# A two-layer graph kernel: one packed table word for each merge turn, and fixed product places with tile-by-tile additions in the last 26 turns

## The chip, the cores and the metric

The kernel runs on one core of a Trainium2 chip. Five engines work beside each other: TensorE (PE in the profile, its weight loads PEld), VectorE (DVE), ScalarE (ACT), GpSimd (POOL) and SyncE (SP). Each has a queue, the sequencer, that reads its instructions in order; the register instructions and branches of a queue are shown as PEldq, DVEq, POOLq and so on, and are not counted as busy. The metric is the time of the device in microseconds (us), lower is better. The kernel before was timed three times: 1838.95, 1840.35 and 1842.72 us, median 1840.35.

## The reference, cut to what matters

There are N = 100,000 nodes with 32 features and E = 50,000 edges sorted by destination. `W1` is 96x64, `W2` is 64x32.

```python
h = max(layernorm(x), 0)
# layer 0: a message for every edge, the largest one for every destination
v = relu(concat(h[src], h[dst], edge_attr) @ W1 + b1) @ W2 + b2
x = x + max(segment_max(v, dst), h)
# layer 1: the mean over the edges of a node of its sources' normalized rows
h = max(layernorm(x), 0)
x = x + segment_sum(h[src], dst) / max(deg, 1)
```

## The kernel before, in words

Edges lie in C = 392 chunks of 128, and J = 49 groups of NB = 8 chunks. Nodes lie in 196 tiles of 512 (128 partitions x 4 nodes x 32 features = 128 columns, `TW`). The rows of all nodes stay in the on-chip tile `nodes`.

The work has four stages. First DVE and PE make tables from the sorted destinations, while POOL gathers `x` rows of the destinations (8 gathers for each of 49 groups, line 497, into `edges`). Second, DVE and ACT normalize all nodes and ACT writes them out as `x_and_last_edge`. Third, for each group, POOL gathers source rows (into `nodes`), and DVE, ACT and PE compute messages and running maxima; SP writes these. Fourth, for each group, POOL gathers the running maximum of each edge's source (lines 539 to 544, into `xs`); DVE and ACT make the value of each edge from it (`edge_values`, line 881) and split it into three bf16 parts, and the sums of the last layer are made in *merge turns*.

A merge turn is the subject of the change. Chunks and node tiles are both sorted, so their merge is a list of steps (chunk, tile); the list has 592 steps, M = 74 turns of 8. Turn i of PE (`sum_turn`, line 1138) does its steps in two halves f of HALF = 4. For one step PE forms the 128-column sum of a tile by 12 products (4 nodes of a partition x 3 bf16 parts) of the chunk's rows with a 0/1 matrix `pick`, which DVE makes with four `tensor_scalar` instructions a half (line 686). Half f writes one PSUM bank `sum_ps[f]` of 4 x 128 columns, a window that begins at the first tile of the half: PE zeroes the whole bank with one product with zeros (line 1144), and each step adds at its place in that window, as two steps of a half can share a tile. DVE then adds the whole window to `nodes` with one 128x512 addition (line 861).

Which chunk and which place a step has is known only at run time. DVE writes them to a table `steps` of 18 words a turn, WORDS = 18: eight chunk offsets, eight places, two first tiles (lines 613 to 624). In each turn PE reads eight chunk words and eight place words from it by two loads into registers (`step_words`, line 302, TENSOR_LOAD in the profile), and DVE reads the two first tiles by one load.

In the first 48 turns the turns run inside the fourth stage, DVE's part between the instructions of `edge_values` (turn i needs `parts_ready` of group i). The last 26 turns, 48 to 73, have no group beside them: PE runs them in the loop of line 1161 and DVE in the loop of line 924. SP stores finished tiles of `nodes` to `out`, two pieces of 256 KB a turn, waiting on the semaphore `added`.

POOL's gathers of a group follow a wait: for the landing of the group before last (lines 504, 511), or that DVE has read the rows of three groups before (line 542). That wait is carried by a semaphore increment of `pool_held`, which nobody reads.

Of the kernel before, what the change touches and what calls it, by code (L numbers as in the profile page):

```python
# [8 lines left out]
I32 = mybir.dt.int32  # L9
ALU = mybir.AluOpType  # L10
# [3 lines left out]
P = 128  # L14
# [3 lines left out]
NB = 8  # L18
GE = NB * P
H4 = 4  # L20
TILE = H4 * P
SHIFT = 9
HALF = 4
# [10 lines left out]
def gnn_kernel(nc, x, src, dst, edge_attr, W1, b1, W2, b2, out):  # L34
# [7 lines left out]
    N, D = x.shape  # L42
    E = src.shape[0]
    IN, HID = W1.shape
    J = -(-E // GE)
    C = J * NB
# [15 lines left out]
    TW = H4 * D  # L62
    NONE = C * P
    DFIRST = 40
    RING = 3
    assert D == Q and IN == 3 * D and HID == 2 * D and TAIL % NB == 0 and 0 < TP < P and J % 2 == 1
    assert NT == TG * J and N < OUTSIDE - TILE and E <= (C - 1) * P and 0 < LASTP < P and (N % H4) == 0
    assert 32 <= FULL and J < M and J <= P and STEPS <= 2 * 512 and STEPS % 2 == 0 and DFIRST < J

    x_aug = nc.dram_tensor("x_and_last_edge", (N, D + 1), F32, kind="Internal").ap()  # L70
    y_dram = nc.dram_tensor("x_plus_h", (N, D), F32, kind="Internal").ap()
# [5 lines left out]
    with ExitStack() as ctx:  # L77
        def sb(name, shape, dt=F32):
            return ctx.enter_context(nc.sbuf_tensor(name, shape, dt))
# [30 lines left out]
        parts = edges[:, :].bitcast(BF16)  # L110
# [25 lines left out]
        top = [C * D]  # L136
# [31 lines left out]
        at = tiny[:, 72:72 + 2 * SB].rearrange("p (w j) -> p w j", w=2)  # L168
# [100 lines left out]
        def cols(v, at, n):  # L269
            return v[:, at:at + n] if isinstance(at, int) else v[:, bass.ds(at, n)]  # L270
# [25 lines left out]
        g_c = g_dram.rearrange("(j k p) -> j p k", p=P, k=NB)  # L296
        masks_g = masks.rearrange("w (j q) e -> w j q e", q=4)

        def step_words(eng, i, at, n, top_value):
            row = steps[0:1, :, :].rearrange("a m w -> a (m w)")  # L300
            row = row[:, i * WORDS + at:i * WORDS + at + n] if isinstance(i, int) else row[:, bass.ds(i * WORDS + at, n)]
            _, v = nc.values_load_multi_w_load_instructions(
                row, engines=(eng.engine,), min_val=0, max_val=top_value,
                skip_runtime_bounds_check_because="the table was clamped to these bounds")
            return v

        def pairs(eng, turn, turns=TURNS):
            turn(0, SLOTS)
# [5 lines left out]
        def _(sp):  # L314
# [154 lines left out]
                    sp.dma_start(tiles_of(o_t, j), node_tiles(j)).then_inc(out_stored, 16)  # L469

            with sp.Fori(0, TURNS - 1) as i:
                sp.wait_ge(added, i * 2 + (J + 1) * 2)
                store(i * 2)
                store(i * 2 + 1)
            sp.wait_ge(added, M * 2)
            store(J - 1)
            sp.wait_ge(out_stored, 16 * (J + 1))

# [1 line left out]
        def _(pool):  # L480
# [20 lines left out]
            def rows_of_dst(j):  # L501
                u, i = j % SLOTS, j // SLOTS
                if j > 1:
                    pool.wait_ge(gathered[u], 16 * NB * i)
                    pool.sem_inc(pool_held, 1)
                gather(lambda k: x_dst[:, j * NB + k, :], x, idx_dst, j, gathered[u])

            def rows_of_src(j):
                u, i = j % SLOTS, j // SLOTS
                if j > 1:  # L510
                    pool.wait_ge(gathered1[u], 16 * NB * i)
                    pool.sem_inc(pool_held, 1)
# [4 lines left out]
            pool.sem_inc(pool_held, 1)  # L517
            rows_of_dst(0)
            pool.wait_ge(idx_in, 32)
            pool.sem_inc(pool_held, 1)  # L520
            for j in range(1, DFIRST):
                rows_of_dst(j)

# [15 lines left out]
            for j in range(J):  # L539
                r, i = j % RING, j // RING  # L540
                if j >= RING:
                    pool.wait_ge(best_ready, j - RING + 1)
                pool.sem_inc(pool_held, 1)
                gather(lambda k: rows2[r][:, k, :], cand_dram, idx, j, gathered2[r])

        @block.vector
        def _(dve):
            chain = [0]

            def link(ins):  # L550
                chain[0] += 1
                ins.then_inc(prep, 1)
                dve.wait_ge(prep, chain[0])
# [59 lines left out]
            words = steps[0:1, :, :]  # L613
            t_row = before.rearrange("p j c -> p (j c)")[0:1, 0:STEPS]
            link(dve.tensor_scalar(t_row, t_b[0:1, :], float(TW), None, ALU.mult))
            dve.tensor_scalar(words[:, :, CHUNKS:CHUNKS + NB], a_b[0:1, :].rearrange("a (m r) -> a m r", r=NB),
                              float(3 * D), None, ALU.mult)
            t8 = t_row.rearrange("a (m r) -> a m r", r=NB)
            for f in range(2):
                first = t8[:, :, f * HALF:f * HALF + 1]  # L620
                dve.tensor_copy(words[:, :, FIRST + f:FIRST + f + 1], first)
                ins = dve.tensor_tensor(words[:, :, PLACE + f * HALF:PLACE + (f + 1) * HALF],
                                        t8[:, :, f * HALF:(f + 1) * HALF], first.to_broadcast([1, M, HALF]), ALU.subtract)
            ins.then_inc(table_ready, 1)
# [59 lines left out]
            def picks(i, f, table, done):  # L684
                for q in range(HALF):
                    ins = dve.tensor_scalar(pick[:, f, q, :], node_of[:, :], cols(table, i * NB + (f * HALF + q), 1),  # L686
                                            None, ALU.is_equal)
                ins.then_inc(done[f], 1)
# [165 lines left out]
                dve.wait_ge(cand_out[u], 16 * (TURNS - u))  # L854
            dve.wait_ge(y_in, 16 * YEARLY)

            def add_sums(t, f, where):
                dve.wait_ge(sum_ready[f], t + 1)
                used(dve, added, t * 2 + f)
                v = cols(nodes, where[f], HALF * TW)  # L860
                dve.tensor_tensor(v, v, sum_ps[f][:, :], ALU.add).then_inc(added, 1)  # L861

            def sum_turn(i):
                where = None
                if not (isinstance(i, int) and i == 0):
                    where = step_words(dve, i - 1, FIRST, 2, (NT - 1) * TW)
                for f in range(2):
                    if where is not None:
                        add_sums(i - 1, f, where)
                    picks(i, f, rel, pick2_ready)  # L870
                    yield

            def third_part(j):
# [50 lines left out]
            with dve.Fori(J - 1, M) as i:  # L924
                for _ in sum_turn(i):
                    pass
            where = step_words(dve, M - 1, FIRST, 2, (NT - 1) * TW)
            for f in range(2):
                add_sums(M - 1, f, where)

        @block.scalar
        def _(act):
# [128 lines left out]
        def _(pe):  # L1061
# [73 lines left out]
                second_phase(j)  # L1135


            def sum_turn(i, fresh):
                chunks = step_words(pe, i, CHUNKS, NB, (C - 1) * 3 * D)
                places = step_words(pe, i, PLACE, NB, (HALF - 1) * TW)  # L1140
                for f in range(2):
                    if not (isinstance(i, int) and i == 0):
                        pe.wait_ge(added, i * 2 + (f - 1))
                    pe.matmul(sum_ps[f][:, :].rearrange("p (q n) -> p q n", n=P), zeros[:, :],  # L1144
                              zeros[:, :].unsqueeze(1).to_broadcast([1, HALF * TW // P, P]), start=True, stop=False)
                    if f == 0 and fresh:
                        pe.wait_ge(parts_ready, i + 1)
                    pe.wait_ge(pick2_ready[f], i + 1)
                    for q in range(HALF):
                        n = f * HALF + q  # L1150
                        rows = [cols(parts, chunks[n] + w * D, D) for w in range(3)]
                        for h in range(H4):
                            for w in range(3):
                                ins = pe.matmul(sum_ps[f][:, bass.ds(places[n] + h * D, D)], pick[:, f, q, h * P:(h + 1) * P],  # L1154
                                                rows[w], start=False, stop=(q, h, w) == (HALF - 1, H4 - 1, 2))
                    ins.then_inc(sum_ready[f], 1)

            sum_turn(0, True)
            with pe.Fori(1, J) as i:
                sum_turn(i, True)  # L1160
            with pe.Fori(J, M) as i:
                sum_turn(i, False)


_INS = ['x', 'src', 'dst', 'edge_attr_32', 'L0_gnn_W1', 'L0_gnn_b1', 'L0_gnn_W2', 'L0_gnn_b2']
# [17 lines left out]
```

## Time and profile before

| What | Value |
|---|---|
| median of three runs | 1840.35 us |
| profiled execution: its time, its span | 1842.05 us, 1839.8 us |
| PE busy, DVE busy, POOL busy | 1016.5 (55%), 1193.5 (65%), 1161.3 (63%) us |
| POOL's gathers (line 497) | 3 x 392, mean 0.97 to 0.995 us each |
| TensorE clock granted over the span | 0.625 of full speed, 0.50 in the fourth stage |
| last gather begins | 1556.06 us |

Times in rows are from the span's start. The profiled execution takes 2.25 us more than its span, and is itself 1.7 us above the median. A row of the chain of waits says when the piece began, how long it held the chain, and what it was; "issue" in it is time for which the profile shows no wait, which includes a queue at work on register instructions. A row on one line of the program gives an instruction's count, shortest, median and longest duration in ns, and the first and last start.

### The profile page before, as it was taken

What the parts mean: (1) busy time and instruction counts of PE and PEld (TensorE: products, weight loads), DVE (VectorE), ACT (ScalarE), POOL (GpSimd) and SP (SyncE); (2) the same over time, 40 slices, a digit from 0 to 9 for tenths busy, and PEclk for the clock granted to TensorE, in tenths of its full rate; (3) what the DMA queues carried; (4) which work ended last, traced back from release to release, by engine and by line L of the source; (5) the groups of instructions that cost most, each with busy time, mean ns of one, the idle gap of its engine ahead of it and who ended that gap; (6) DMA issues with size and microseconds to landing.
All of it is one profiled execution on the core that took longest, in us unless ns stands there. A gap on an engine that the chain in (4) does not pass through costs nothing.

```text
span 1839.8 us, 34321 instructions
## 1 busy us (share of the span) xinstructions
PE 1016.5 (55%) x8754; PEld 699.4 (38%) x8755; DVE 1193.5 (65%) x3159; ACT 265.3 (14%) x639; POOL 1161.3 (63%) x1188
## 2 busy tenths in 40 slices
PE   4688860000333465555566446766666665666566
PEld 2333320000222344434444234555455554555454
DVE  8699988899333477677677557676766666433333
ACT  0000005532100121122222111111111111000000
POOL 7777777777777777777777377777777776000000
PEclk9999995555656567676766655555555555555555
DMA  4362008842333466566566652222222221011111
GB/s 48 90 179 52 14 13 208 213 108 56 58 70 59 85 112 118 105 117 118 108 122 108 117 114 47 56 47 56 47 47 56 47 55 37 23 54 49 57 46 51
DMA packets 471755, 145.65 MB, mean 79 GB/s; under 512 B 312665, under 2 KB 471483, under 8 KB 471728
## 3 DMA queue, kind: packets, MB, share of 16 engines
q1 hardware_dynamic: 399818, 111.69, 26.1%
q0 software_dynamic: 37632, 19.54, 8.2%
q10 hardware_dynamic: 34278, 14.16, 2.8%
q14 instruction: 22, 0.18, 0.0%
q8 instruction: 5, 0.08, 0.0%
HBM read 82.74 MB, written 62.53 MB: 79 GB/s over the span
## 4 chain that ended last, share of the span: by engine, by line
POOL 58%; issue 25%; PE 11%; DMA 5%; DVE 2%; ACT 0%; DVEq 0%; POOLq 0%; SPq 0%; ACTq 0%
POOL xs L497 21%; POOL edges L497 18%; POOL nodes L497 18%; PE bank L1154 8%; DMA edges<-in_x,edges 2%; PE bank L1144 2%; DMA nodes<-x_and_last_edge,idx 1%; DVE nodes L861 1%; DMA edges<-in_dst 1%; PE bank L1126 1%; DMA xs<-running_max,idx 0%; PE bank L1130 0%; ACT nodes L1022 0%; ACT nodes L1025 0%; DMA running_max<-nodes 0%
## 5 line engine op out<-in xcount | busy, mean ns | idle before, releaser
L497 POOL DMA_INDIRECT xs<-running_max,idx x392 | 388.8, 992 | 142.4 <-issue 119.2
L497 POOL DMA_INDIRECT edges<-in_x,edges x392 | 390.1, 995 | 126.5 <-issue 117.2
L497 POOL DMA_INDIRECT nodes<-x_and_last_edge,idx x392 | 380.4, 970 | 125.5 <-issue 123.1
L1154 PE MATMUL bank<-edges,pick 128*128 x7104 | 427.9, 195 | 44.1 <-DVE pick L686 43.4
L1154 PEld LDWEIGHTS bank<-edges,pick 128*128 128x128 bf16 x7104 | 379.4, 107 | 143.1 <-issue 110.3
L1126 PE MATMUL bank<-nodes,scr 128*128 128x256 f32 x588 | 246.5, 604 | 319.0 <-DVE nodes L789 319.0
L1126 PEld LDWEIGHTS bank<-nodes,scr 128*128 128x128 f32 x588 | 180.0, 316 | 382.8 <-issue 189.3
L1144 PE MATMUL bank<-zeros 1*128 1x512 bf16 x148 | 88.8, 600 | 245.9 <-issue 129.1
L861 DVE TENSOR_TENSOR nodes<-nodes,bank 128x512 f32 x148 | 101.0, 682 | 188.0 <-PE bank L1154 176.0
L686 DVE TENSOR_SCALAR pick<-node_of,edges 128x512 bf16<-128x512 f16 x592 | 174.4, 358 | 13.9 <-PE bank L1098 5.4
L1098 PE MATMUL bank<-pick,edges 128*128 128x512 bf16 x592 | 155.5, 387 | 36.4 <-DVE pick L686 34.3
L686 DVE TENSOR_SCALAR pick<-node_of,rel 128x512 bf16<-128x512 f16 x592 | 173.1, 354 | 0.0
L1130 PE MATMUL bank<-nodes,scr 128*128 128x256 f32 x196 | 66.7, 471 | 141.8 <-ACT nodes L1022 141.0
L767 DVE TENSOR_REDUCE st<-nodes 128x8 f32 (+1 forms) x49 | 20.6, 420 | 163.0 <-DMA nodes<-x_and_last_edge,idx 162.9
L889 DVE TENSOR_TENSOR scr<-xs,scr 128x256 f32<-128x256 f32 x49 | 21.0, 428 | 150.5 <-DMA xs<-running_max,idx 150.5
L1144 PEld LDWEIGHTS bank<-zeros 1*128 1x128 bf16 x148 | 14.6, 99 | 256.5 <-issue 132.3
L1098 PEld LDWEIGHTS bank<-pick,edges 128*128 (+1 forms) x592 | 56.3, 98 | 133.9 <-issue 90.7
L1130 PEld LDWEIGHTS bank<-nodes,scr 128*128 128x128 f32 x196 | 39.2, 222 | 171.9 <-ACT nodes L1022 166.4
L1014 ACT ACTIVATE nodes<-nodes 128x8 int32 (+1 forms) x49 | 10.5, 215 | 325.4 <-DMA nodes<-x_and_last_edge,idx 325.4
L802 DVE SCALAR_TENSOR_TENSOR carry<-carry,nodes 32x1 f32<-32x1 f32 x196 | 41.7, 213 | 11.3
L1025 ACT ACTIVATE nodes<-bank,b_sb 128x256 f32<-128x256 f32 x49 | 35.2, 719 | 73.0 <-PE bank L1130 73.0
L1045 ACT ACTIVATE edges<-scr 128x256 f32 (+1 forms) x49 | 20.4, 417 | 151.4 <-DVE scr L876 151.4
(145 smaller groups left out, 1044.3 us busy)
## 6 DMA issues: line engine op xcount, KB each, us to landing
x_h_gain_of_edge<-nodes SPq DMA_DIRECT2D x147, 128.0 KB, 3.0
scr<-x_h_gain_of_edge SPq DMA_DIRECT2D x49, 384.0 KB
x_and_last_edge<-scr ACTq DMA_DIRECT2D x48, 264.0 KB, 2.8
nodes<-segment_masks SPq DMA_DIRECT2D x98, 128.0 KB
nodes<-in_x SPq DMA_DIRECT2D x48, 256.0 KB
out<-nodes SPq DMA_DIRECT2D x48, 256.0 KB
x_plus_h<-nodes SPq DMA_DIRECT2D x39, 256.0 KB, 2.8
nodes<-x_plus_h SPq DMA_DIRECT2D x39, 256.0 KB, 3.3
```

What stands on the lines that cost most here:

```text
L497: pool.indirect_dma_start(rows(k), None, table, bass.IndirectOffsetOnAxis(ap=index[:, c:c + 1], axis=0)).then_inc(landed, 16)
L686: ins = dve.tensor_scalar(pick[:, f, q, :], node_of[:, :], cols(table, i * NB + (f * HALF + q), 1), None, ALU.is_equal)
L767: dve.tensor_reduce(both[:, 0], XS, AX_X, ALU.add)
L802: dve.scalar_tensor_tensor(to, carry[lanes, u:u + 1], pens[u][lanes, 1, EW - 1:EW], local[lanes, EW - 1:EW], ALU.add, ALU.max).then_inc(ca ...
L861: dve.tensor_tensor(v, v, sum_ps[f][:, :], ALU.add).then_inc(added, 1)
L889: dve.tensor_tensor(best, rows2[r], pk[u][:, :, 1], ALU.max).then_inc(best_ready, 1)
L1025: act.activation(msg.rearrange("p (i k) -> p k i", k=NB), msg_ps.rearrange("p (k i) -> p k i", k=NB), ACT.Identity, bias=b2_sb[:, 0:1]).th ...
L1098: ins = pe.matmul(t_ps[b][:, :], cols(mark, i * NB + (n - b * P), P), pick[:, f, q, :], start=begin and n == 0, stop=end and n == NB - 1)
L1126: ins = pe.matmul(hid_ps[:, w * EW:(w + 1) * EW], w1_sb[:, o, w, :], v, start=o == 0, stop=o == 2)
L1130: ins = pe.matmul(msg_ps, w2_sb[:, w, :], hid[:, w * EW:(w + 1) * EW], start=w == 0, stop=w == 1)
L1144: pe.matmul(sum_ps[f][:, :].rearrange("p (q n) -> p q n", n=P), zeros[:, :], zeros[:, :].unsqueeze(1).to_broadcast([1, HALF * TW // P, P]) ...
L1154: ins = pe.matmul(sum_ps[f][:, bass.ds(places[n] + h * D, D)], pick[:, f, q, h * P:(h + 1) * P], rows[w], start=False, stop=(q, h, w) == ( ...
```

## The change

There are three parts.

1. **One word a turn.** The table has one 32-bit word a turn: 9 bits of the first chunk and 3 bits for how far each of the seven other steps' chunks lies beyond it. Both PE and DVE load this one word, and work out chunk, tile and place with register instructions (`chunk_of`, `tile_of`, `place_of`). DVE builds the table in the first stage with shifts and ORs.
2. **The last 26 turns.** Turns 48 to 73 (`tile_turn`, `add_tiles`) don't use a window: step q of a half always writes columns 128 q of the bank, with a product that starts its sum, so the product with zeros is gone; DVE adds each of the four tiles by itself, one 128x128 addition each, and each waits for the one before. Turn 73 does only its first half. Turns 0 to 47 (`window_turn`, `add_window`) keep the window.
3. **Gathers.** The increments of `pool_held` ahead of gathers are gone, so that the first gather of a group carries the wait itself. Only the increment ahead of the first gather of source rows (line 528) stays.

```diff
-        CHUNKS, PLACE, FIRST, WORDS = 0, NB, 2 * NB, 2 * NB + 2
-        steps = sb("steps", [1, M, WORDS], I32)
+        steps = sb("steps", [1, M], I32)
...
-        def step_words(eng, i, at, n, top_value):
-            row = steps[0:1, :, :].rearrange("a m w -> a (m w)")
-            row = row[:, i * WORDS + at:i * WORDS + at + n] if isinstance(i, int) else row[:, bass.ds(i * WORDS + at, n)]
+        def step_word(eng, i):
+
+            row = steps[0:1, i:i + 1] if isinstance(i, int) else steps[0:1, bass.ds(i, 1)]
...
+        def more_of(word, n):
+            return word >> (FIELD + (n - 1) * BITS) & ((1 << BITS) - 1) if n else 0
+
+        def chunk_of(word, n):
+            first = word & ((1 << FIELD) - 1)
+            return (first + more_of(word, n) if n else first).with_bounds(min_val=0, max_val=C - 1)
+
+        def tile_of(word, i, n, top=NT - 1):
+            return (i * NB + n - chunk_of(word, n)).with_bounds(min_val=0, max_val=top)
+
+        def place_of(word, f, q):
+            n = f * HALF + q
+            return (more_of(word, f * HALF) - more_of(word, n) + q).with_bounds(min_val=0, max_val=HALF - 1) if q else 0
...
                 if j >= RING:
                     pool.wait_ge(best_ready, j - RING + 1)
-                pool.sem_inc(pool_held, 1)
                 gather(lambda k: rows2[r][:, k, :], cand_dram, idx, j, gathered2[r])
...
-            link(dve.tensor_scalar(t_row, t_b[0:1, :], float(TW), None, ALU.mult))
...
+            for n in range(1, NB):
+                link(dve.tensor_tensor(step_bits[:, :, 0] if n < NB - 1 else steps[:, :],
+                                       a_row[:, :, 0] if n == 1 else step_bits[:, :, 0], step_bits[:, :, n], ALU.bitwise_or))
...
+            def add_tiles(t, f, word):
+                dve.wait_ge(sum_ready[f], t + 1)
+                for q in range(HALF):
+                    dve.wait_ge(added, (t - (J - 1)) * NB + (DONE + f * HALF + q))
+                    v = cols(nodes, tile_of(word, t, f * HALF + q, NT) * TW, TW)
+                    dve.tensor_tensor(v, v, sum_ps[f][:, q * TW:(q + 1) * TW], ALU.add).then_inc(added, 1)
...
+            with dve.Fori(J, M - 1) as i:
+                for _ in sum_turn(i, add_tiles):
                     pass
...
+            def tile_turn(i, halves=2):
+                word = step_word(pe, i)
+                for f in range(halves):
...
+                        pe.wait_ge(added, (i - J) * NB + (DONE + (f + 1) * HALF))
...
+                    pe.wait_ge(pick2_ready[f], i + 1)
+                    for q in range(HALF):
+                        ins = pair(sum_ps[f][:, q * TW:(q + 1) * TW], f, q, chunk_rows(word, f * HALF + q), True, True)
+                    ins.then_inc(sum_ready[f], 1)
```

What this makes of PE's program in the loop of the last turns: `ISA` and `REGISTER_ALU` are register instructions of the queue, and `MATMUL` stands for a product with its weight load. Before, from the product with zeros to the end of the first step:

```order
L1144 MATMUL bank<-zeros 128x512 [waits added]
L1148 REGISTER_ALU
L1154 ISA [waits pick2_ready0]
L1154 MATMUL bank<-edges,pick 128x32
L1154 ISA
L1154 MATMUL bank<-edges,pick 128x32
L1154 ISA
L1154 MATMUL bank<-edges,pick 128x32
L1154 ISA
L1154 MATMUL bank<-edges,pick 128x32 x3
```

Now the first step and the beginning of the second:

```order
L1192 REGISTER_ALU [waits added]
L1160 REGISTER_ALU [waits pick2_ready0]
L1160 ISA
L1160 MATMUL bank<-edges,pick 128x32
L1160 ISA
L1160 MATMUL bank<-edges,pick 128x32
L1160 ISA
L1160 MATMUL bank<-edges,pick 128x32 x10
L1160 REGISTER_ALU x2
L1160 ISA
L1160 MATMUL bank<-edges,pick 128x32
```

Six register instructions a step (three before the first products, three more before three products each) have become five, and the ten last products of a step follow without one between them. In the first 48 turns a step that isn't the first of its half has nine now: two `REGISTER_ALU` and seven `ISA`.

On DVE, in the loop of the last turns, the first half of a turn before, from the load to the first two of the four instructions for `pick`:

```order
L302 TENSOR_LOAD steps
L31 REGISTER_ALU [waits sum_ready0]
L861 ISA [waits added]
L861 TENSOR_TENSOR nodes<-nodes,bank 128x512
L686 ISA
L686 TENSOR_SCALAR pick<-node_of,rel 128x512
L686 ISA
L686 TENSOR_SCALAR pick<-node_of,rel 128x512
```

And now, from the load to the second of the four additions:

```order
L304 TENSOR_LOAD steps
L877 ISA [waits sum_ready0]
L879 REGISTER_ALU [waits added]
L879 REGISTER_ALU
L879 ISA
L879 TENSOR_TENSOR nodes<-nodes,bank 128x128
L877 REGISTER_ALU
L879 ISA [waits added]
L879 REGISTER_ALU
L879 ISA
L879 TENSOR_TENSOR nodes<-nodes,bank 128x128
```

Behind the wait for the addition before stand three register instructions ahead of each further addition. The order of the instructions on POOL is the same but for the increments.

## Rows read from the trace of the kernel before

**Rows 1.** Page, section 4: the chain that ended last, by engine and line.

```profile
POOL 58%; issue 25%; PE 11%; DMA 5%; DVE 2%; ACT 0%; DVEq 0%; POOLq 0%; SPq 0%; ACTq 0%
```

**Rows 2.** Busy time by stretch: PE, PEld, DVE, ACT, POOL, then clock, DMA.

```profile
1049.00:1064.10 15.10, 0.00 (x0) 0.00 (x0) 0.42 (x1) 0.00 (x0) 11.31 (x12) 0.50 1.04 236
1049.00:1079.40 30.40, 4.13 (x62) 3.31 (x62) 9.09 (x28) 2.68 (x7) 23.05 (x24) 0.50 0.83 187
1049.00:1557.20 508.20, 320.77 (x4557) 250.50 (x4557) 339.00 (x994) 73.88 (x191) 388.81 (x392) 0.50 0.25 59
1556.00:1840.00 284.00, 183.35 (x2710) 144.23 (x2708) 100.40 (x287) 2.38 (x6) 1.04 (x1) 0.50 0.16 45
```

**Rows 3.** Waits of POOL: total us, times, longest.

```profile
POOL xs L497 <- issue: 119.2, 391, 0.3
```

**Rows 4.** Chain of waits between 1604 and 1626: start, us, what.

```profile
1604.93 0.60 PE bank L1144
1605.53 2.90 PE bank L1154 x48
...
1608.96 2.61 PE bank L1154 x48
...
1611.61 0.04 DVEq L31
...
1611.70 0.05 DVEq L861
...
1611.80 0.70 DVE nodes L861
1612.50 0.81 issue
...
1620.86 4.50 issue
```

**Rows 5.** Line 302, the table loads, in 1496:1502, 1611:1614, 1620:1626 and overall.

```profile
L302 PEldq TENSOR_LOAD <-steps x2: 1944/1944/1945, 1496.7 to 1498.8; - x2
L302 PEldq TENSOR_LOAD <-steps x2: 592/594/597, 1611.8 to 1612.6; - x2
L302 PEldq TENSOR_LOAD <-steps x2: 2231/2426/2620, 1620.2 to 1622.6; - x2
L302 DVEq TENSOR_LOAD <-steps x74: 523/529/776, 1083.3 to 1825.2; - x74
```

**Rows 6.** Register instructions, line 1154 in 1616.5:1619.8, line 686 in 1620.1:1622.

```profile
L1154 PEldq FUSED_REGOPS  x24: 46/46/60, 1616.6 to 1619.6; - x24
L686 DVEq FUSED_REGOPS  x4: 57/57/57, 1620.2 to 1620.6; - x4
```

**Rows 7.** Groups of instructions by line.

```profile
L861 DVE TENSOR_TENSOR nodes<-nodes,bank 128x512 f32 x148 | 101.0, 682 | 188.0 <-PE bank L1154 176.0 <-issue 10.8
L889 DVE TENSOR_TENSOR scr<-xs,scr 128x256 f32<-128x256 f32 x49 | 21.0, 428 | 150.5 <-DMA xs<-running_max,idx 150.5
```

**Rows 8.** DVE in order of time, 1554 to 1577, and the last addition.

```profile
1555.33 0.19 DVE L903 RECIPROCAL st<-st 128x8 f32<-128x8 f32 x1
1555.66 0.17 DVE L905 TENSOR_TENSOR st<-st,rdeg 128x8 f32<-128x8 f32 x1
...
1562.56 1.14 DVE L686 TENSOR_SCALAR pick<-node_of,rel 128x512 bf16<-128x512 f16 x4
...
1571.52 0.69 DVE L861 TENSOR_TENSOR nodes<-nodes,bank 128x512 f32 x1 [0.50 <-PE bank L1154]
...
1576.88 0.69 DVE L861 TENSOR_TENSOR nodes<-nodes,bank 128x512 f32 x1 [3.62 <-PE bank L1154]
...
1836.45 0.69 DVE L861 TENSOR_TENSOR nodes<-nodes,bank 128x512 f32 x1 [2.45 <-PE bank L1154]
```

**Rows 9.** Line 520, the wait for the second group's indices, and POOL behind it.

```profile
L520 POOLq EVENT_SEMAPHORE  x1: 17/17/17, 16.4 to 16.4; - x1
17.16 0.94 POOL L497 DMA_INDIRECT edges<-in_x,edges  x1 [3.81 <-DMA edges<-in_dst]
```

More of the change, by code:

```diff
@@ L297, in gnn_kernel @@
         masks_g = masks.rearrange("w (j q) e -> w j q e", q=4)
-        def step_words(eng, i, at, n, top_value):
-            row = steps[0:1, :, :].rearrange("a m w -> a (m w)")
-            row = row[:, i * WORDS + at:i * WORDS + at + n] if isinstance(i, int) else row[:, bass.ds(i * WORDS + at, n)]
+        def step_word(eng, i):
+            row = steps[0:1, i:i + 1] if isinstance(i, int) else steps[0:1, bass.ds(i, 1)]
             _, v = nc.values_load_multi_w_load_instructions(
-                row, engines=(eng.engine,), min_val=0, max_val=top_value,
-                skip_runtime_bounds_check_because="the table was clamped to these bounds")
-            return v
+                row, engines=(eng.engine,), min_val=0, max_val=(1 << FIELD + (NB - 1) * BITS) - 1,
+                skip_runtime_bounds_check_because="the word was packed from these fields")
+            return v[0]
+        def more_of(word, n):
[8 more added lines that the diff above has]
+            return (more_of(word, f * HALF) - more_of(word, n) + q).with_bounds(min_val=0, max_val=HALF - 1) if q else 0
         def pairs(eng, turn, turns=TURNS):
@@ L923, in _ @@
                 pass
-            with dve.Fori(J - 1, M) as i:
-                for _ in sum_turn(i):
-                    pass
-            where = step_words(dve, M - 1, FIRST, 2, (NT - 1) * TW)
-            for f in range(2):
-                add_sums(M - 1, f, where)
+            for _ in sum_turn(J - 1):
+                pass
+            with dve.Fori(J, M - 1) as i:
+                for _ in sum_turn(i, add_tiles):
+                    pass
+            for _ in sum_turn(M - 1, add_tiles, halves=1):
+                pass
+            add_tiles(M - 1, 0, step_word(dve, M - 1))
         @block.scalar
@@ L1135, in _, with pair, chunk_rows, window_turn @@
                 second_phase(j)
-            def sum_turn(i, fresh):
-                chunks = step_words(pe, i, CHUNKS, NB, (C - 1) * 3 * D)
-                places = step_words(pe, i, PLACE, NB, (HALF - 1) * TW)
+            def pair(into, f, q, rows, start, stop):
+                for h in range(H4):
+                    for w in range(3):
+                        ins = pe.matmul(into[:, h * D:(h + 1) * D], pick[:, f, q, h * P:(h + 1) * P],
+                                        rows[:, w * D:(w + 1) * D], start=start and w == 0,
+                                        stop=w == 2 and (start or (stop and h == H4 - 1)))
+                return ins
+            def chunk_rows(word, n):
+                return cols(parts, chunk_of(word, n) * (3 * D), 3 * D)
+            def window_turn(i):
+                word = step_word(pe, i)
                 for f in range(2):
@@ L1149, in sum_turn @@
                     for q in range(HALF):
[L1150 to L1155, printed above, removed]
-                    ins.then_inc(sum_ready[f], 1)
[L1158 to L1162, printed above, removed]
+                        into = cols(sum_ps[f], place_of(word, f, q) * TW, TW)
+                        ins = pair(into, f, q, chunk_rows(word, f * HALF + q), False, q == HALF - 1)
+                    ins.then_inc(sum_ready[f], 1)
+            def tile_turn(i, halves=2):
+                word = step_word(pe, i)
+                for f in range(halves):
+                    if isinstance(i, int) and i == J - 1:
+                        pe.wait_ge(added, DONE - 1 + f)
+                    else:
+                        pe.wait_ge(added, (i - J) * NB + (DONE + (f + 1) * HALF))
+                    if isinstance(i, int) and i == J - 1 and f == 0:
+                        pe.wait_ge(parts_ready, J)
+                    pe.wait_ge(pick2_ready[f], i + 1)
+                    for q in range(HALF):
+                        ins = pair(sum_ps[f][:, q * TW:(q + 1) * TW], f, q, chunk_rows(word, f * HALF + q), True, True)
+                    ins.then_inc(sum_ready[f], 1)
+            window_turn(0)
+            with pe.Fori(1, J - 1) as i:
+                window_turn(i)
+            tile_turn(J - 1)
+            with pe.Fori(J, M - 1) as i:
+                tile_turn(i)
+            tile_turn(M - 1, halves=1)
 _INS = ['x', 'src', 'dst', 'edge_attr_32', 'L0_gnn_W1', 'L0_gnn_b1', 'L0_gnn_W2', 'L0_gnn_b2']
```

50 lines of the change are left out of this document (23 added, 27 removed).

## The prediction

> **What bounds the kernel now.** I read the chain of waits first: POOL holds 58% of the span, "issue" 25%, PE 11% [rows 1]. So the span falls into two: up to the last gather the pace is POOL's, and behind it PE's. The table by stretch gives both. In the fourth stage's 508 us POOL does its 392 gathers, 10.37 us for a group of eight, and TensorE's clock is at 0.50, its lower level of 1.2 GHz [rows 2]. POOL never starves there: all 391 gaps are put down to issue, 0.30 us each and never longer [rows 3], at group boundaries as elsewhere. From 1556 to the end POOL is idle, PE busy for 65% and DVE for 35% of 284 us [rows 2]. There only the chain itself tells what sets a turn.
>
> In that tail the chain repeats every 20.4 us, two turns [rows 4]. From the product with zeros at 1604.93 to the end of the last product at 1611.57 are 6.64 us of work. Then an even turn loses 1.74 us (to 1613.31) and an odd one some 3.7 us more: "issue" is 0.81 us in the one place and 4.50 in the other [rows 4]. The loads of the table tell why. PE makes two, one after the other: 0.59 us each ahead of an even turn, 2.23 and 2.62 ahead of an odd one in the tail, 1.94 each in the stage before; DVE's 74 loads of two words take 0.53 in either turn [rows 5]. A turn's row is 72 bytes, so the eight-word reads of odd turns start 8 bytes off a multiple of 16. Even turn 8.37 us, odd 12.07, mean 10.2.
>
> The Trainium skill (Advanced Engine Details and Errata, SBUF Cachelines) says that reads which go from one 16-byte line to another are slower; the parity of 0.59 against 1.94 us agrees, and one 4-byte word can't straddle a line.
>
> And the products themselves: the 48 of a half take 2.6 to 2.9 us [rows 4], with 24 register instructions among them, the first at 1616.6 and the last at 1619.6 [rows 6]: (1619.6 - 1616.6) / 23 = 0.13 us a slot, though each is busy 0.046. 24 slots are 3.0 us, all of the half. PE's products are bound by its own queue's register instructions.
>
> **The change part by part.** The sum is made on the profiled execution, 1842.05 us with 2.25 us outside its span of 1839.8; it stands 1.7 us above the median of the runs.
>
> *Gathers, 0.* 140 waits leave their increment (47 + 47 + 46 groups). The queue of POOL runs ahead of the gathers: 12 of them fill the first 15.1 us and 24 the first 30.4 us of the stage [rows 2]; the gaps at group starts are no longer than the rest [rows 3]. So a wait that is long satisfied costs nothing now, and the 0.02 us of an increment are hidden. I take 0. The ends: if a gather with its own wait is looked at only when POOL has nothing left, each group start costs what a start from empty costs: wait over at 16.4, gather at 17.16 [rows 9], 0.77 us against the 0.30 of a gap, +0.47. 140 x 0.47 = +66 us. Below: one or two of POOL's few long issue gaps may fall away as its program is shorter, -4.
>
> *Table, 0.* DVE builds the table with some fifteen small instructions in place of six, about +3 us near 26 us of the span, where POOL gathers from the input alone. Nothing of POOL's waits for it.
>
> *First 48 turns, 0.* Each step that isn't first in its half has nine register instructions now and the first five: 32 a half at 0.13 for ISA and 0.09 for the plain ones (two of DVE's in 0.22 us between the end of the products and the addition, [rows 4], so 0.09 to 0.13): 3.7 us a half, 7.4 a turn, +1.4 for branch, one load and zeros: 8.8 us, where it was 8.4 and 12.07. Below POOL's 10.37, so it is hidden; turn 47 ends PE's part about where it did, near 1571. If 16 plain instructions cost 0.13 each, 9.4 us, still hidden. Cover is gone only above 10.37.
>
> *Last 26 turns.* PE: 20 or 21 register instructions a half, of which 12 ISA: 4 x (3 x 0.125 + 2 x 0.09) = 2.2 us, up to 2.9 if the ten products in a row hold the queue as long as three register instructions do now. Zeros product gone. The edge of a turn was 1.74 us with two short loads; less one load and what goes with it (1612.6 - 1611.8, [rows 5]) it is 1.0, and I take 1.2 with the new instructions ahead of the first products. A PE turn is 2 x 2.2 + 1.2 = 5.6, at most 7.0 us. The odd turns' extra 3.7 us go.
>
> DVE then: now one 128x512 addition, 0.69 us. A 128x256 one takes 0.428 [rows 7], so 256 columns cost 0.26 and 128 columns come to 0.29. But each waits for the one before and has three register instructions behind the wait. Between products and addition two such with their wait take 0.22 us (1611.58 to 1611.80) [rows 4]; one costs 0.14 from the end of the reciprocal at 1555.52 to 1555.66 [rows 8]; four in a row stand 0.13 apart [rows 6]. Three: 0.33 to 0.40, I take 0.38. So a further tile costs 0.67 us, a half's four 0.29 + 3 x 0.67 = 2.3 us (the first's instructions run while the `pick` instructions before it do). With four `pick` instructions, 1.14 us [rows 8], a half is 3.45. At the edge the queue must branch, load a word (0.52) and do four register instructions, 1.9 us, with 1.4 of work left on DVE to cover: +0.5. DVE's turn: 2 x 3.45 + 0.5 = 7.4, I take 7.45.
>
> So the bound moves from PE to DVE. The mutual waits allow it: from `pick` of half 1, PE does half 1 (2.4), edge (1.2), half 0 (2.4), then DVE a turn: 13.5 us for two turns, under 14.9. So 10.2 becomes 7.45.
>
> The Trainium skill (VectorE: DVE Perf Modes, the section on the errata of SBUF-source operations) speaks against this change: every instruction pays a fixed cost, so tile at 512 or more. Its formula (N + 151) / 0.96 GHz gives 0.69 us for 512, as row and rule agree, and 0.29 for 128. By fixed costs alone the four additions cost 1.16 us and not 0.69.
>
> *Sum.* The last addition of turn 47 begins at 1571.52, PE's half just done [rows 8]. PE's edge ends near 1572.5, its first half 2.4 us later: the first addition of turn 48 at 1574.9 instead of 1576.88 [rows 8]. Turn 72's first: 1574.9 + 24 x 7.45 = 1753.7. Then half 0 and `pick` 3.45, half 1 2.3, load and register instructions 0.75, turn 73's four tiles 2.3: 1762.5. Behind the last addition (ends 1837.14, [rows 8]) stand 2.66 us of storing: 1765.1. That is 74.7 us less than 1839.8, so 1842.05 - 74.7 = 1767.4; I state 1767.
>
> **The rivals.**
>
> *A: waits between additions are free.* DVE's additions then cost 0.29 each, its turn 2 x (1.16 + 1.14) + 0.5 = 5.1, and PE's 5.6 to 7.0 is the bound, 6.3. 25 x (7.45 - 6.3) = 29 us less: 1738. For it: a dependent pair without register instructions between starts within 0.04 us. Against: with one between, 0.14 [rows 8].
>
> The Trainium skill (VectorE: DVE Perf Modes, The DRAIN you can't avoid) has a rule that a semaphore after each of eight copies costs nothing extra; it would give rival A's 1738. The reciprocal's 0.14 us speaks against it here.
>
> *B: POOL's queue stops at each gather that waits.* +66 us as above: 1767 + 66 = 1833. For it: one start from empty, 0.77 us [rows 9]. Against: no row; the wait is long over when POOL gets there.
>
> *C, slower: the same place, dearer.* The wait is read only once the gather before has ended, and the whole 0.77 to 0.8 us comes on top of the 0.30 gap. 140 x 0.8 = 112 us: 1767 + 112 = 1879. It decides from 75 / 140 = 0.53 us a group start. Against it: a start from empty (0.77) already holds what a gap (0.30) holds.
>
> *D: DVE's queue is dearer.* The addresses take more arithmetic than the rows show, 0.55 for 0.38: six such gaps in a turn, +1.0 us, 8.5: +25 us, 1792.
>
> The clock is no rival: six and a half us of products without a pause left it at 0.50 [rows 2], and a faster array would not speed up a queue.
>
> **How the numbers follow.** Forecast 75%, with its own range 1752 to 1784 (DVE's turn 6.9 to 8.1), A 10%, B 5%, C 4%, D 6%. The range of 1743 to 1794 takes in the forecast's own, D and the upper part of A, and leaves B, C and the rest of A, under 2 in 10. A difference of over 0.2%, 3.7 us, can be told from none here. Faster: all but C and some of what I don't see: 0.94. Within 0.2%: 0.01, slower 0.05.
>
> **What would show it.** Right: gaps of POOL still 0.30 us and its last gather near 1556; PE's loads one a turn, about 0.5 to 0.6 us whatever the parity; no product with zeros behind turn 47; in the tail DVE without long waits and turns 7.4 us apart; additions of 128x128 at 0.29 us, 0.67 apart. A shows as PE without pauses and 6.3 us. B and C show as gaps of 0.8 or 1.1 us at every eighth gather. Wrong altogether: turns in the stage of POOL over 10.37 us, so that POOL waits for `best_ready`.

## The result, and the profile after

The changed kernel takes 1755.97 us (median of 4 runs, 1753.60 to 1756.91), the kernel before 1839.65 us (4 runs, 1838.69 to 1842.72): a ratio of 0.954, 95% interval 0.9524 to 0.9557. The forecast was 1767 us in a range of 1743 to 1794. The profiled execution of the changed kernel took 1756.74 us, its span is 1754.9 us.

The chain of waits of the changed kernel by engine, from the page. It answers to [rows 1]: PE's 11% have become 3%, and DVE with its queue has 8%.

```profile
POOL 64%; issue 23%; DVE 5%; DVEq 3%; PE 3%; DMA 1%; ACT 0%; POOLq 0%; SPq 0%; ACTq 0%
```

Busy time by stretch (PE, PEld, DVE, ACT, POOL, then clock, DMA share, GB/s), which answers to [rows 2]:

```profile
1049.00:1557.20 508.20, 349.47 (x4588) 255.94 (x4589) 345.35 (x999) 74.40 (x192) 384.77 (x392) 0.50 0.25 59
1556.00:1755.00 199.00, 140.73 (x2579) 119.87 (x2577) 118.89 (x432) 1.97 (x5) 0.00 (x0) 0.50 0.22 65
```

The stage of the gathers is as long as before. The tail has gone from 284 to 199 us, and TensorE's clock is 0.50 in it, as it was. That PE is busy for 71% of these 199 us and DVE for 60% doesn't say which of them bounds the tail. The waits do. The first row is POOL's over the whole span ([rows 3]), the others are those between 1575 and 1750 us (total, times, longest):

```profile
POOL xs L513 <- issue: 119.2, 391, 0.3
...
PE bank L1160 <- DVE nodes L879: 26.1, 26, 1.4
PE bank L1160 <- DVE pick L697: 22.5, 23, 1.2
...
DVE nodes L879 <- DVE nodes L879: 58.1, 148, 0.8
DVE nodes L879 <- issue: 10.5, 23, 0.5
DVE nodes L879 <- PE bank L1160: 0.8, 1, 0.8
```

PE's products pause twice a turn, 1 us each, and both pauses are put down to DVE. Not all of that is waiting: the run with additions at fixed columns, below, has pauses of 0.86 and 0.17 us in a turn where PE has nothing to wait for, so about 1 us of the 2 is the work of PE's own queue. DVE waits for PE once in the whole stretch. What it waits for is itself: an addition for the addition before. DVE in order of time shows how, in one turn of the tail (start, us, what, and the idle time ahead of it):

```profile
1643.36 0.29 DVE L879 TENSOR_TENSOR nodes<-nodes,bank 128x128 f32 x1 [0.45 <-issue]
1644.02 0.29 DVE L879 TENSOR_TENSOR nodes<-nodes,bank 128x128 f32 x1 [0.38 <-DVE nodes L879]
1644.68 0.29 DVE L879 TENSOR_TENSOR nodes<-nodes,bank 128x128 f32 x1 [0.37 <-DVE nodes L879]
1645.33 0.29 DVE L879 TENSOR_TENSOR nodes<-nodes,bank 128x128 f32 x1 [0.36 <-DVE nodes L879]
1645.54 1.14 DVE L697 TENSOR_SCALAR pick<-node_of,rel 128x512 bf16<-128x512 f16 x4
1646.59 0.28 DVE L879 TENSOR_TENSOR nodes<-nodes,bank 128x128 f32 x1
1647.36 0.29 DVE L879 TENSOR_TENSOR nodes<-nodes,bank 128x128 f32 x1 [0.49 <-DVE nodes L879]
1648.01 0.29 DVE L879 TENSOR_TENSOR nodes<-nodes,bank 128x128 f32 x1 [0.36 <-DVE nodes L879]
1648.65 0.29 DVE L879 TENSOR_TENSOR nodes<-nodes,bank 128x128 f32 x1 [0.36 <-DVE nodes L879]
1648.86 1.13 DVE L697 TENSOR_SCALAR pick<-node_of,rel 128x512 bf16<-128x512 f16 x4
1650.44 0.29 DVE L879 TENSOR_TENSOR nodes<-nodes,bank 128x128 f32 x1 [0.45 <-issue]
```

Additions of 0.29 us stand 0.65 to 0.67 apart, 0.77 in one place. The four `pick` instructions take 1.14. At a turn's edge 0.45 us is lost to issue, the queue's load and register instructions. The next turn's first addition starts at 1650.44, 7.08 us later. From the first addition of turn 48 at 1572.08 to that of turn 72 at 1742.25 there are 24 turns of 7.09 us; in the kernel before, a turn was 8.37 or 12.07.

Table loads of the changed kernel (min, median, max in ns), against [rows 5]:

```profile
L304 PEldq TENSOR_LOAD <-steps x74: 296/302/492, 1041.6 to 1745.0; - x74
L304 DVEq TENSOR_LOAD <-steps x74: 300/304/555, 1080.9 to 1748.0; - x74
```

And a turn of the first 48, beside the gathers, from the chain of waits of the changed kernel (start, us, what):

```profile
1559.45 0.60 PE bank L1173
1560.05 0.57 PE bank L1160 x12
1560.62 0.17 issue
1560.80 0.88 PE bank L1160 x12
1561.68 0.32 issue
1561.99 0.88 PE bank L1160 x12
1562.88 0.33 issue
```

A step of twelve products takes 0.88 us and is followed by 0.3 us of the queue's own work. With its nine register instructions a step is 1.2 us, and the turn is some 9.5 us.

### The profile page after: what moved, and what is told of

Same layout as the page of the kernel before. It is cut to its first block, busy times and chain, and to the rows that moved or that the text cites. A ratio compares the mean times of both kernels' runs of the same rounds, so it can differ in the third digit from the quotient of the medians.

```text
span 1754.9 us, 35406 instructions
## 1 busy us (share of the span) xinstructions
PE 1002.0 (57%) x8654; PEld 680.5 (39%) x8655; DVE 1221.2 (70%) x3317; ACT 264.8 (15%) x639; POOL 1158.3 (66%) x1188
## 4 chain that ended last, share of the span: by engine, by line
POOL 64%; issue 23%; DVE 5%; DVEq 3%; PE 3%; DMA 1%; ACT 0%; POOLq 0%; SPq 0%; ACTq 0%
POOL edges L513 22%; POOL xs L513 21%; POOL nodes L513 20%; DVE nodes L879 3%; DVEq L879 2%; DVE pick L697 2%; PE bank L1145 1%; PE bank L1160 1%; DMA edges<-in_dst 1%; PE bank L1149 0%; DVEq L697 0%; DMA nodes<-x_and_last_edge,idx 0%; DMA xs<-running_max,idx 0%; ACT nodes L1041 0%; DVE nodes L800 0%
## 5 line engine op out<-in xcount | busy, mean ns | idle before, releaser
L1160 PE MATMUL bank<-edges,pick 128*128 x7056 | 440.0, 194 | 169.8 <-DVE pick L697 75.9
L513 POOL DMA_INDIRECT xs<-running_max,idx x392 | 385.7, 984 | 142.9 <-issue 119.2
L1160 PEld LDWEIGHTS bank<-edges,pick 128*128 128x128 bf16 x7056 | 365.7, 106 | 277.6 <-issue 243.1
L879 DVE TENSOR_TENSOR nodes<-nodes,bank 128x128 f32 x204 | 58.6, 287 | 73.2 <-DVE nodes L879 60.2
L1173 PE MATMUL bank<-zeros 1*128 1x512 bf16 x96 | 57.6, 600 | 46.9 <-DVE nodes L872 31.6
L872 DVE TENSOR_TENSOR nodes<-nodes,bank 128x512 f32 x96 | 65.5, 682 | 11.8 <-issue 5.7
```

The lines of the kernel that those rows point to most:

```text
L513: pool.indirect_dma_start(rows(k), None, table, bass.IndirectOffsetOnAxis(ap=index[:, c:c + 1], axis=0)).then_inc(landed, 16)
L879: dve.tensor_tensor(v, v, sum_ps[f][:, q * TW:(q + 1) * TW], ALU.add).then_inc(added, 1)
L1160: ins = pe.matmul(into[:, h * D:(h + 1) * D], pick[:, f, q, h * P:(h + 1) * P], rows[:, w * D:(w + 1) * D], start=start and w == 0, stop=w ...
```

## The experiments

The theory: the tail is DVE's, and DVE's pace is set by the register instructions that stand between two additions, behind a wait. Of what was gained, one part comes from the loads of the table, one from the fixed places. Its rivals are that PE's queue would be the bound anyway, that the wait itself is what costs, and that the increments of POOL matter. The experiments were made in two groups: the kernel before took 1840.80 us beside the increments, the padded rows, the windows to the end and `pick` between the additions, and 1840.55 us beside the other three, and each ratio is against its own.

**The increments alone.** The kernel before, without the increments of `pool_held` ahead of gathers, all but the one of line 528 (145 of 146 are gone, which the expectation counts as 143 of 144). One of the places:

```
                 if j > 1:
                     pool.wait_ge(gathered[u], 16 * NB * i)
-                    pool.sem_inc(pool_held, 1)
```

> The kernel before with the third part of the change alone: 143 of the 144 increments ahead of gathers gone, the gathers carry their waits. Theory 1 (the waits are over long before POOL gets there, and the 4 us by which the changed kernel's last gather comes earlier are spread between executions): 1839 us, within 3 us of the kernel before; gaps of POOL 0.30 us at group starts. Theory 2 (the increments cost 0.02 us each on POOL, hidden nowhere): 2 to 4 us less, 1836, with a gather stage of 505 us instead of 508. Rival B of the prediction: +66 us, gaps of 0.8 us at every eighth gather.

1837.55 us (12 runs) against 1840.80 (17 runs), ratio 0.9987 (0.9975 to 0.9999). POOL's gaps in the last stage are those of [rows 3] to the digit: 119.2 us, 391 of them, the longest 0.3. The part is worth 0 to 5 us, about what executions differ by, and a small share of the 84 at most; the time lies between the two theories, 1839 and 1836, so whether it is worth 3 us or none stays open. B and C are out: a gather that carries a wait which is long over leaves no gap of POOL's longer than it was.

**The alignment alone.** The kernel before, two words more in each row, so that every row starts on a multiple of 16 bytes:

```
-        CHUNKS, PLACE, FIRST, WORDS = 0, NB, 2 * NB, 2 * NB + 2
+        CHUNKS, PLACE, FIRST, WORDS = 0, NB, 2 * NB, 2 * NB + 4
```

> The kernel before with one number changed: a row of the table has 20 words instead of 18, so that every turn's two loads of eight words begin at a multiple of 16 bytes. Theory 1 (it is the start of a load off a multiple of 16 bytes that costs): all 148 loads of PE take 0.59 us, odd turns of the tail fall from 12.07 to 8.37 us, 13 x 3.7 = 48 us less, 1791 us; the stage of the gathers stays, as POOL sets it. Theory 2 (every second turn is slow for another reason, such as the fetch of PE's loop body): odd turns stay at 12.07 us, 1839 us.

1791.79 us (4 runs), ratio 0.974 (0.9723 to 0.9757). All of PE's loads are short now, and every turn of the tail takes 8.39 us:

```profile
L302 PEldq TENSOR_LOAD <-steps x148: 586/592/790, 1039.1 to 1778.7; - x148
L302 DVEq TENSOR_LOAD <-steps x74: 523/526/781, 1081.7 to 1778.7; - x74
```

So 49 of the changed kernel's 84 us were to be had by eight bytes of padding.

**What kind of misalignment.** The kernel before with rows of 19 words, whose loads start 0, 12, 8 and 4 bytes past a multiple of 16 in turn:

```
-        CHUNKS, PLACE, FIRST, WORDS = 0, NB, 2 * NB, 2 * NB + 2
+        CHUNKS, PLACE, FIRST, WORDS = 0, NB, 2 * NB, 2 * NB + 3
```

> The kernel before with table rows of 19 words (76 bytes), so that the loads start 0, 12, 8 and 4 bytes past a multiple of 16 in turn. If what costs is a start off a multiple of 16: PE's eight-word loads take 0.59 us in one turn of four and about 2 to 2.6 in the other three; the mean of PE's turn in the tail is (8.4 + 3 x 12.1) / 4 = 11.2 us in place of 10.2, the time about 1840 + 26 = 1866 us (1855 to 1875). If what costs is only an odd multiple of 8 bytes (or a start in the second half of a line): 0.59 in two turns of four, 1840 us. DVE's loads of two words take 0.52 us at offsets 0, 8 and 4, and show by the offset of 12 what a load costs that goes over a multiple of 16: 0.52 if only the start counts, over 1 us if the crossing does.

1873.52 us (a single run). Loads of two turns in the tail, then all 74 of DVE's:

```profile
L302 PEldq TENSOR_LOAD <-steps x2: 2122/2336/2550, 1603.0 to 1605.3; - x2
L302 DVEq TENSOR_LOAD <-steps x1: 524/524/524, 1603.9 to 1603.9; - x1
...
L302 PEldq TENSOR_LOAD <-steps x2: 592/594/597, 1626.8 to 1627.5; - x2
...
L302 DVEq TENSOR_LOAD <-steps x74: 520/525/777, 1086.9 to 1856.8; - x74
```

PE's two loads are short in one turn of four and long in three, and the turns go 8.4, 12, 12, 12 us. All three starts off a multiple of 16 make an eight-word load long. The time is 33 us longer than that of the kernel before, where 26 were expected: with three long turns in four the turns beside the gathers come to 10.55 us on average, over POOL's 10.37, so they fall behind, and the first addition of turn 48 comes at 1588.5 us and not at 1576.9. DVE's two-word loads take 0.52 to 0.54 at all four offsets but their first, the one of 12 included, where the two words lie on both sides of a multiple. So a crossing as such doesn't cost in a load of two words; what does is a load of eight words that starts between two multiples. Why, no run shows.

**The word, and windows to the end.** The changed kernel with the window turn (zeros, places from the word, one 512-column addition) in all turns. Turn 73 does only its half 0, as in the changed kernel:

```
-            with dve.Fori(J, M - 1) as i:
-                for _ in sum_turn(i, add_tiles):
+            with dve.Fori(J - 1, M - 1) as i:
+                for _ in sum_turn(i):
                     pass
...
             with pe.Fori(J, M - 1) as i:
-                tile_turn(i)
+                window_turn(i, False)
```

> The changed kernel with the first and third part only: one packed word a turn, but windows, the product with zeros and one addition of 512 columns a half in all turns; turn 73 still does its first half only. Theory 1 (PE's queue is the bound at 0.12 us a register instruction): nine of them a step instead of six make a half 4.2 us, a turn 9.5 us as the changed kernel shows it beside the gathers, and the last 25.5 turns take 242 us instead of 266: 1816 us with the gathers of before, 1812 with those of the changed kernel. Theory 2 (the register instructions of window turns are hidden beside the products, as I had priced them at 8.8 us a turn): 1798 us.

1809.00 us (4 runs), ratio 0.9822 (0.9802 to 0.9841). The fixed places with their tile additions are worth 1809 - 1756 = 53 us. The other 1841 - 1809 = 32 are not the word's alone. Against the profiled execution of the kernel before, the 24 turns from 48 on give 24 x (10.19 - 9.38) = 19 us and the half turn that is dropped at the end some 6; the rest lies ahead of turn 48, where this execution's gathers happened to end 9 us earlier. Every turn of its tail takes 9.38 us. Its chain:

```profile
1695.52 0.60 PE bank L1171
1696.12 0.43 PE bank L1158 x12
1696.55 0.15 issue
1696.70 0.88 PE bank L1158 x12
1697.58 0.33 issue
```

Against the padded rows' 8.39 us that is 1.0 us a turn more: the word saves 2 x 0.59 - 0.30 = 0.88 us of loads, so its arithmetic, by this difference, costs 1.0 + 0.88, some 1.9 us a turn.

**`pick` between the additions.** The changed kernel with DVE's instructions in another order in turns 49 to 72, nothing else:

```
+                for q in range(HALF):
+                    dve.wait_ge(added, (t - (J - 1)) * NB + (DONE + f * HALF + q))
+                    v = cols(nodes, tile_of(word, t, f * HALF + q, NT) * TW, TW)
+                    dve.tensor_tensor(v, v, sum_ps[f][:, q * TW:(q + 1) * TW], ALU.add).then_inc(added, 1)
+                    ins = dve.tensor_scalar(pick[:, f, q, :], node_of[:, :], cols(rel, i * NB + (f * HALF + q), 1),
+                                            None, ALU.is_equal)
```

> The changed kernel with the four pick instructions of a half put between its four additions in turns 49 to 72, so that the wait for an addition and its register instructions run while a pick instruction is at work. Theory 1 (DVE is the bound of the tail, 7.09 us a turn, and 0.37 us ahead of each further addition is the queue alone): DVE's half falls from 3.5 to 2.3 us, its turn to 5.0, and PE becomes the bound with two halves of 2.3 and an edge of 1.25: 5.9 us a turn. 24 x 1.2 = 28 us less than the changed kernel: 1728 us. Theory 2 (PE is the bound of the tail already): a turn stays at 7.09 us, 1756.

1732.06 us (4 runs), ratio 0.941 (0.9388 to 0.9433): 24 us better than the changed kernel, with the same instructions; 28 were expected. DVE in order of time, PE's first products of a turn, and the waits between 1575 and 1725 us:

```profile
1640.55 0.29 DVE L887 TENSOR_TENSOR nodes<-nodes,bank 128x128 f32 x1
1640.75 0.35 DVE L888 TENSOR_SCALAR pick<-node_of,rel 128x512 bf16<-128x512 f16 x1
1641.21 0.29 DVE L887 TENSOR_TENSOR nodes<-nodes,bank 128x128 f32 x1
...
1642.27 2.60 PE L1175 MATMUL bank<-edges,pick 128*128 x48 [0.86 <-DVE nodes L887]
...
PE bank L1175 <- DVE nodes L887: 20.2, 23, 0.9
...
DVE nodes L887 <- PE bank L1175: 18.4, 22, 0.9
```

The additions stand as far apart as before, 0.66 us, but the `pick` instructions now lie between them. The turn is 6.16 us, and DVE now waits for PE once a turn, 0.8 us. PE's pause of 0.86 us looks like a wait for DVE, but the next run has the same pause where nothing holds PE: it is the edge of PE's turn, the branch, the load and the register instructions ahead of the first product. So PE is the bound now, and DVE was the bound before, by what stood in its queue, not by its work.

**Additions at fixed columns.** The changed kernel with the waits of the additions kept and the arithmetic of their addresses gone, and with it DVE's load of the word in the tail (left out: to which tile a sum goes):

```
-                    v = cols(nodes, tile_of(word, t, f * HALF + q, NT) * TW, TW)
+                    v = nodes[:, (NT - HALF + q) * TW:(NT - HALF + q + 1) * TW]
```

> The changed kernel with the additions of the last 26 turns at four fixed columns (left out: which tile the sums go to). Their order and their waits on each other are kept; what goes is the table load and the arithmetic of the addresses, three of the four register instructions between two additions. Theory (the register instructions behind a wait are the price, not the wait): the spacing of two additions falls from 0.65 to about 0.35 us (0.30 to 0.45), DVE's turn to about 5, and PE's own, 5.9 to 6.2 us, becomes the bound: 25 x (7.09 - 6.0) = 27 us less than 1756, 1729 us (1724 to 1736). Rival (the wait itself costs the 0.37 us): the spacing stays at 0.6 or more, and the time falls only by the load and the edge, to 1745 to 1756 us.

1732.05 us (4 runs), ratio 0.9398 (0.937 to 0.9426). DVE in order of time, PE's first products of a turn, and the waits between 1575 and 1725:

```profile
1642.68 1.25 DVE L879 TENSOR_TENSOR nodes<-nodes,bank 128x128 f32<-128x128 f32 x4 [1.13 <-PE bank L1160]
1643.85 1.13 DVE L697 TENSOR_SCALAR pick<-node_of,rel 128x512 bf16<-128x512 f16 x4
1645.33 1.25 DVE L879 TENSOR_TENSOR nodes<-nodes,bank 128x128 f32<-128x128 f32 x4 [0.35 <-PE bank L1160]
...
1646.07 2.60 PE L1160 MATMUL bank<-edges,pick 128*128 x48 [0.86 <-DVE nodes L879]
...
PE bank L1160 <- DVE nodes L879: 20.7, 24, 0.9
...
DVE nodes L879 <- PE bank L1160: 37.9, 49, 1.3
```

Four additions take 1.25 us from the first start to the last end: 0.32 apart, each still waiting for the one before. One register instruction still stands ahead of each wait and runs while the addition before is at work. So from the end of an addition to the start of the next are 0.03 us with the wait alone, and the three register instructions behind the wait add 0.33. DVE waits for PE twice a turn, and the turn is 6.13 us. That is PE's own pace: the profile puts PE's pause of 0.86 us down to an addition, but the products from 1646.07 on need only the additions of the half that begins at 1642.68, which end at 1643.93, over 2 us before. It is also what rival A had said: 6.3 us a turn and 1738.

The Trainium skill (VectorE: DVE Perf Modes, The DRAIN you can't avoid) says that a semaphore behind each of a row of copies costs nothing extra. This run's 0.32 us comes near to it, 0.03 above the addition's own 0.29, where nothing stands behind the wait. No run has these additions without the wait; the `pick` instructions, which don't wait for each other, start 0.26 us apart though each takes 0.35.

**Rows for both engines.** With `pick` between the additions the turn is 6.16 us, PE's own pace, and both queues have five register instructions a step. So I took the packed word out of that kernel and put rows of 20 words back. For the last turns a row holds the tiles' own addresses, and PE and DVE load eight words each (against the changed kernel, two of the places):

```
-                    v = cols(nodes, tile_of(word, t, f * HALF + q, NT) * TW, TW)
+                    v = cols(nodes, where[f * HALF + q], TW)
...
-                word = step_word(pe, i)
+                chunks = step_words(pe, i, CHUNKS, NB, (C - 1) * 3 * D)
```

> The changed kernel with the pick instructions between the additions, but with the old table in rows of 20 words (80 bytes) in place of the packed word: in the last turns PE loads its eight chunk addresses and DVE its eight tile addresses, both in one load, so PE has three register instructions a step in place of five, and DVE three a step in place of five. If the queues' register instructions set the pace: a PE step of about 0.55 us in place of 0.62 to 0.66, a load of 0.59 in place of 0.30, a turn of about 5.5 us in place of 6.16; 25 x 0.66 = 16 us less than 1732, 1716 us (1712 to 1722). If the products or DVE's additions and pick instructions themselves set the pace of that kernel, the turn stays at 6.1 to 6.4 and the time at 1732 to 1740. It also bears on the gathers of the last stage, which took 388 to 389 us of busy time with the old table and 385 to 386 with the packed word: 388 again if it goes with the table.

1695.64 us (4 runs, 1693.36 to 1696.00), ratio 0.9209 (0.9184 to 0.9233): 60 us better than the changed kernel, 36 of them beyond the run with `pick` between the additions, and 145 better than the kernel before. I had expected 1716: right in direction, 20 us too small in size. DVE in order of time, the loads, and PE's instructions of line 1163 in half a turn (1642.0 to 1643.7):

```profile
1640.40 0.28 DVE L868 TENSOR_TENSOR nodes<-nodes,bank 128x128 f32 x1
1640.60 0.35 DVE L870 TENSOR_SCALAR pick<-node_of,rel 128x512 bf16<-128x512 f16 x1
1640.87 0.28 DVE L868 TENSOR_TENSOR nodes<-nodes,bank 128x128 f32 x1
...
L305 PEldq TENSOR_LOAD <-steps x122: 586/592/780, 1040.3 to 1683.8; - x122
L305 DVEq TENSOR_LOAD <-steps x74: 523/528/775, 1081.0 to 1685.4; - x74
...
L1163 PEldq FUSED_REGOPS  x12: 42/46/46, 1642.0 to 1643.5; - x12
```

DVE's steps are 0.46 us in place of 0.66. On PE the half's twelve register instructions, three a step, go from 1642.0 to 1643.5, (1643.5 - 1642.0) / 11 = 0.14 us a slot: a step is 0.40 us, and its ten products in a row hide beneath them. I had reckoned 0.55, as if these stood partly beside. The turn is 4.77 us from 1567.89 to 1682.27, and DVE waits for PE once a turn, 1.0 us, so PE's queue is still the bound. The turns beside the gathers are back to six register instructions a step, and the first addition of turn 48 comes at 1567.89, where it was 1572.08.

## Why the prediction was right, point by point

**Gathers, 0: right.** The gaps are the same 0.3 us. POOL's last gather ends 4.2 us earlier than in the profiled execution of the kernel before (1552.93 against 1557.10), 3.1 of it as shorter gathers in the last stage: 385.7 us busy against 388.8. I first took this for an effect of the change. The table isn't the cause: that stage's gathers took 388.2 and 389.3 us in the first two experiments, both on the old table, but 385.7 and 385.1 in the last two that use it. Nor are the increments: the 389.3 and the 385.1 both have them. In the nine profiled executions the stage's end lies anywhere from 1547.9 to 1557.1. It is how executions differ, as far as these show. The sum is made on one of them, and its start inherits that execution's luck.

**Table, 0: right.** POOL's first gathers are where they were. **Loads: the term was too large.** I took 0.52 us for one word by the two-word loads, and it is 0.30. And the reason given for the long loads, a read that goes over a multiple of 16 bytes, doesn't hold for two words: such a load took no longer than the others.

**First 48 turns: hidden, as said.** The turn was put at 8.8 us, or 9.4 if plain instructions cost 0.13 each, and it is about 9.5: the upper value was the right one. It stays below POOL's 10.37.

**PE's part of the last turns.** Put at 5.6 to 7.0, 6.3 in rival A. Its own pace is 6.13 to 6.16 where DVE doesn't hold it up.

**DVE as the new bound: right, and by the mechanism given.** 0.67 us a further tile was forecast, 0.65 to 0.67 measured. The turn came out at 7.09 and not 7.45. The four additions of a half are as I said. What was too large is the rest: from the last addition's start to the next half's first there are 1646.59 - 1645.33 = 1.26 us, reckoned 0.29 + 1.14 = 1.43, for the `pick` instructions begin before the addition ends and the next addition before they do; and at the edge 1650.44 - 1648.65 = 1.79 us, reckoned 1.93, with a load of 0.30 in it where I had 0.52. That is 0.31 of the 0.36, and the rest I had added in rounding 7.4 up. This is the term that was mis-sized, and 24 turns of it are 24 x 0.36 = 8.6 us.

**The sum.** The first addition of turn 48: 1574.9 forecast, 1572.08 measured, -2.8. POOL's end came 4.2 earlier, by luck; from there on it took 1.4 longer than forecast, most of it because turn 47, which stands behind the last gathers, lasts 9.5 us and not 8.4. To turn 72: -8.6. From there to the end of the span 11.4 was forecast, and it is 1754.9 - 1742.25 = 12.65, +1.3: the last turn's additions stand 0.75 apart, as straight-line code has more register instructions between them, and what stands behind the last one takes 3.3 us and not 2.66. Together -10.1, which is 1765.1 - 1754.9 to 0.1. Outside the span stand 1.8 us and not 2.25, and the median is 0.8 below the profiled execution.

**The rivals.** A: its price was right (1732 against 1738), its condition wasn't met, for the waits cost 0.03 us each but the address arithmetic behind them isn't free. B and C: out by the first experiment. D: the gap was 0.36 us, not 0.55.

What I didn't see: padding the rows alone brings 49 us, and the packed word, which replaces it, 32 at most.

## What to carry to other kernels

Where small instructions take addresses from registers, count the register instructions in each engine's queue: here one took 0.09 to 0.14 us on average, and they, not the products or the additions, set the pace. Load ready addresses in rows that start on 16 bytes rather than packing them into a word and taking it apart: eight words cost 0.59 us, the packed word 0.30 and then, in turns with a window, some 1.9 us of arithmetic. Keep a wait next to the instruction that needs it, with independent work between two dependent ones; the same instructions in another order were worth 24 us.

## What the hardware showed that I had not expected

- A load of eight words into registers took 0.59 us from a multiple of 16 bytes and 1.93 to 2.65 from 4, 8 or 12 bytes past one; two words took 0.52 to 0.54 at every offset, one word 0.30 (the first loads of a kernel aside).
- Twelve products of 32 columns, 0.027 us apart when free, disappear beneath three register instructions: a step of PE is 0.40 us with three of them and 0.62 to 0.66 with five.
- An addition on DVE that carries its wait for the addition just before starts 0.03 us after the end of that one, and 0.37 after it with three register instructions behind the wait.
- The profile can call an engine's own queue a wait: PE's pause of 0.86 us at the edge of a turn is put down to an addition that it had no need to wait for.
